# Reordering the jobs of a batched spectral solver and moving one addition of its updates from TensorE to VectorE

## The edit

The list of jobs is reordered. Group 0 is formed, group 1 is formed, and group 0 runs its first four sweeps by itself. Then the mid of group 0 is cut into four parts, each followed by one sweep of group 1; the mid of group 1 into four parts, each followed by one of the second four sweeps of group 0; the final of group 0 into four parts with the second sweeps of group 1; and the final of group 1 into eight parts with the eight sweeps of group 2, whose mid comes between the fourth and the fifth. The gather and reset ahead of a run of sweeps become a job of their own (pivot). In a sweep TensorE no longer adds the old matrix and ScalarE no longer copies the sum: VectorE computes old * mask - PSUM and writes it to the matrix. In the final stage the result's matmuls take two neighbouring operands at once (128 columns instead of twice 64), with one more copy by GpSimd, and go over the four frequencies in the inner loop.

```diff
 def order():
 
-    out = [("form", 0), ("form", 1)]
+    a, b, c = 0, 1, 2
+    out = [("form", a, 0), ("pivot", a, 0), ("form", b, 0)]
+    out += [("sweep", a, k) for k in range(LB)] + [("pivot", b, 0)]
+    for k in range(LB):
+        out.append(("mid", a, k))
+        if k == LB - 1:
+            out.append(("pivot", a, LB))
+        out.append(("sweep", b, k))
+    for k in range(LB):
+        out.append(("mid", b, k))
+        if k == LB - 1:
+            out.append(("pivot", b, LB))
+        out.append(("sweep", a, LB + k))
+    for k in range(LB):
+        out.append(("final", a, k))
+        if k == LB - 1:
+            out += [("form", c, 0), ("pivot", c, 0)]
+        out.append(("sweep", b, LB + k))
     for k in range(2 * LB):
-        for g in (0, 1):
-            out.append(("sweep", g, k))
-            if k == LB - 1:
-                out.append(("mid", g))
-            if k == 2 * LB - 1 and g == 0:
-                out += [("final", 0), ("form", 2)]
-    for k in range(2 * LB):
-        out.append(("sweep", 2, k))
-        if k == 0:
-            out.insert(len(out) - 1, ("final", 1))
-        if k == LB - 1:
-            out.append(("mid", 2))
-    out.append(("final", 2))
-    return out
+        if k == LB:
+            out += [("mid", c, 0), ("pivot", c, LB)]
+        out += [("final", b, k), ("sweep", c, k)]
+    return out + [("final", c, 0)]
...
-    for g in range(LB):
-        less[:, g] = -np.eye(P) * (i // (2 * B) != g)[:, None]
-    c["less"] = less.reshape(P, LB * P)
+    c["mask"] = i[:, None] // (2 * B) != np.arange(LB)[None]
...
-        z_t = work.rearrange("p a f n -> p (a f n)")[:, 0:2 * QUAD * L].rearrange("p (a f n) -> p a f n", a=2, f=QUAD)
+        z_and_q = work.rearrange("p a f n -> p (a f n)")[:, 0:4 * QUAD * L].rearrange("p (a f n) -> p a f n", a=2, f=QUAD)
...
+            elif kind == "pivot":
+                jobs.append((kind, g, k, 0, 0))
...
-                where += list(quads_of(g))
-                jobs.append((kind, g, 0, at, len(where)))
+                qs, parts = list(quads_of(g)), parts_of[kind, g]
+                where += qs[len(qs) * k // parts:len(qs) * (k + 1) // parts]
...
+                    def copy_beside(m):
+                        if m >= 2:
+                            pool.wait_ge(S["y_done"], m - 1)
+                        pool.tensor_copy(z_and_q[:, m % 2, :, L:2 * L], M[:, home(final_quads[m]), :, :]).then_inc(S["q_beside"], 1)
...
+                    for at, (kind, g, k, lo, hi) in enumerate(jobs):
+                        if kind == "pivot":
                             for t in GROUPS[g]:
-                                reset(set_job_at[g, 0, t])
+                                reset(set_job_at[g, k, t])
                         elif kind == "sweep" and k % LB != LB - 1:
                             for t in GROUPS[g]:
                                 reset(set_job_at[g, k + 1, t])
                         elif kind == "mid":
-                            pool.wait_ge(S["upd_copied"], 2 * jobs[jobs.index((kind, g, k, lo, hi)) - 1][4])
-                            if finals_before(kind, g):
-                                pool.wait_ge(S["y_done"], finals_before(kind, g))
+                            pool.wait_ge(S["upd_copied"], swept(g, LB - 1))
+                            if before("final", at):
+                                pool.wait_ge(S["y_done"], before("final", at))
                             for m in range(lo, hi):
                                 copy_p(m)
                                 if m > lo:
                                     store_part(m - 1)
                             store_part(hi - 1)
-                            for t in GROUPS[g]:
-                                reset(set_job_at[g, LB, t])
                         elif kind == "final":
-                            pool.wait_ge(S["s_done"], mids_before(kind, g))
-                            pool.wait_ge(S["upd_copied"], 2 * [j for j in jobs if j[:3] == ("sweep", g, 2 * LB - 1)][0][4])
-                            for m in range(lo, hi):
-                                copy_q(m)
-                                if m > lo:
-                                    store_y(m - 1)
+                            done = mid_quads[0:before("mid", at)]
+                            pool.wait_ge(S["s_done"], len(done))
+                            for n in range(2):
+                                pool.wait_ge(S[f"part_stored{n}"], 16 * len([q for q in done if q % 2 == n]))
+                            pool.wait_ge(S["upd_copied"], swept(g, 2 * LB - 1))
+                            for m in range(lo, hi, 2):
+                                two = range(m, min(m + 2, hi))
+                                for n in two:
+                                    copy_q(n)
+                                for n in two:
+                                    copy_beside(n)
+                                for n in two:
+                                    if n > lo:
+                                        store_y(n - 1)
...
-                            pe.wait_ge(S["upd_copied"], 2 * u)
+                            pe.wait_ge(S["upd_copied"], u)
                         for t in range(n):
                             for c in range(QUAD):
                                 rows = u_emb[quadrant(cls(p, c)), u % 2, t]
                                 ins = pe.matmul(psum[2 + c][:, L * t:L * t + L], rows.rearrange("p q r m -> p (q r m)"),
-                                                real_half(rows), start=t == 0, stop=False)
+                                                real_half(rows), start=t == 0, stop=t == n - 1)
                         ins.then_inc(S["upd_done"], 1)
 
-                    def add(u):
-                        q, n, p, sj = sweep_units[u]
-                        for c in range(QUAD):
-                            piv = cls(p, c)
-                            ins = pe.matmul(psum[2 + c][:, 0:L * n].rearrange("p (t n) -> p t n", n=L),
-                                            K["less"][:, P * piv:P * piv + P], M[:, home(q):home(q) + n, c, :],
-                                            start=False, stop=True)
-                            if c % 2:
-                                ins.then_inc(S["added"], 1)
...
+                        pe.wait_ge(S["q_beside"], m + 1)
                         if m >= 2:
                             pe.wait_ge(S["y_copied"], m - 1)
                         bank = psum[2 + m % 2][:, 0:2 * C].rearrange("p (r n) -> p r n", r=2)
                         as_columns = K["ident"].rearrange("p (q r i) -> p r q i", q=LB, r=2)
+                        for r in range(2):
+                            for f in range(QUAD):
+                                lhs = x_turned[:, m % 2, f, :] if r else part_in[:, m % 2, f, NB:2 * NB]
+                                pe.matmul(bank[quadrant(f), r, :], lhs, z_and_q[:, m % 2, f, :], start=r == 0, stop=False)
                         for f in range(QUAD):
-                            h = quadrant(f)
-                            pe.matmul(bank[h, :, 0:L].rearrange("p r (q i) -> p r q i", q=LB), part_in[:, m % 2, f, 0:NB],
-                                      as_columns, start=True, stop=False)
-                        for f in range(QUAD):
-                            h = quadrant(f)
-                            for r in range(2):
-                                lhs = x_turned[:, m % 2, f, :] if r else part_in[:, m % 2, f, NB:2 * NB]
-                                pe.matmul(bank[h, r, 0:L], lhs, z_t[:, m % 2, f, :], start=False, stop=False)
-                                ins = pe.matmul(bank[h, r, L:], lhs, M[:, home(final_quads[m]), f, :], start=False, stop=r == 1)
+                            ins = pe.matmul(bank[quadrant(f), :, 0:L].rearrange("p r (q i) -> p r q i", q=LB), part_in[:, m % 2, f, 0:NB],
+                                            as_columns, start=False, stop=True)
                         ins.then_inc(S["y_done"], 1)
...
-                            if jobs[j - 1][0] != "sweep":
-                                settle(j)
+                            settle(j)
                             apply(lo)
                             turn_u(lo)
                             for u in range(lo, hi):
@@ -1022,22 +1030,22 @@
                                 update(u)
                                 if u + 1 < hi:
                                     turn_u(u + 1)
-                                add(u)
                         elif kind == "mid":
                             settle(j)
                             form_b(lo)
                             turn(lo)
-                            form_b(lo + 1)
+                            if lo + 1 < hi:
+                                form_b(lo + 1)
                             solve_b(lo)
                             for m in range(lo, hi):
                                 if m + 1 < hi:
                                     turn(m + 1)
```

(116 more changed lines are left out.)

## What the kernel has to compute

```python
def cal_wfft_ortho(weight, n, cout, cin):
    vfft = transpose(rfft2(weight, s=(n, n), norm='ortho'), (2, 3, 0, 1))
    vH = conj(swapaxes(vfft, -1, -2))
    wfft = vH @ vfft
    wfft = wfft + 1e-05 * mean(diagonal(wfft)) * eye
    return I - 2.0 * (vfft @ solve(wfft, vH))

def reference(x, weight, bias):            # x: (32, 128, 32, 32) f32, weight: (128, 127, 3, 3)
    v = group_norm(x, G=32)
    xfft = rfft2(pad(v, 1), norm='ortho')  # per frequency: (cin, batch)
    zfft = cal_wfft_ortho(weight, 34, 128, 127) @ xfft
    z = irfft2(zfft, norm='ortho')[:, :, 1:-1, 1:-1] + bias[:, None, None]
    return x + z
```

## The kernel as it stood

| what | before |
| --- | --- |
| median of the runs | 4632.53 us |
| lowest and highest run | 4618.93 and 4641.57 us |
| time of the profiled execution | 4624.4 us |
| its span | 4622.3 us |
| mean granted TensorE clock | 0.834 |
| TensorE matmul busy | 3435.1 us (74%) |
| VectorE busy | 1680.7 us (36%) |
| ScalarE busy | 1439.2 us (31%) |
| GpSimd busy | 617.0 us (13%) |

### Its profile

The page is one execution under the profiler, slowest core; times in us unless marked ns, Lnnn a source line. Parts: engine busy times, 40 slices in busy tenths (PEclk is TensorE's granted clock), DMA queues, the critical chain, the costliest instruction groups (busy, mean ns, idle before and its releaser), DMA issues. The chain is left out here.

```text
span 4622.3 us, 103785 instructions
## 1 busy us (share of the span) xinstructions
PE 3435.1 (74%) x45917; PEld 2577.0 (56%) x45917; DVE 1680.7 (36%) x4071; ACT 1439.2 (31%) x2979; POOL 617.0 (13%) x1186
## 2 busy tenths in 40 slices
PE   6848488888989889888887788775368424737667
PEld 3548245555767567655556766773246313637667
DVE  3356089998000500089992003003420364001222
ACT  2313134444333433344442223222223212211111
POOL 3300000000222122200002221220002000210000
PEclk6679689999999999989998889787789767866666
DMA  5351410000333133300002221220013000223332
GB/s 163 84 117 14 89 32 2 2 2 8 65 71 72 29 70 67 74 4 2 2 2 59 80 71 32 75 82 24 1 23 68 20 1 1 70 70 105 113 113 86
DMA packets 289645, 238.49 MB, mean 52 GB/s; under 512 B 218328, under 2 KB 231768, under 8 KB 288360
## 3 DMA queue, kind: packets, MB, share of 16 engines
q1 hardware_dynamic: 257952, 149.07, 13.6%
q0 software_dynamic: 31248, 82.79, 6.0%
HBM read 128.38 MB, written 103.28 MB: 50 GB/s over the span
## 5 line engine op out<-in xcount | busy, mean ns | idle before, releaser
L1207 DVE STREAM_TRANSPOSE arena<-arena 128x1024 f32<-128x1024 f32 (+1 forms) x24 | 25.6, 1068 | 1934.9 <-ACT arena L1068 1932.6
L898 PE MATMUL psum<-arena 128*128 128x448 f32 (+1 forms) x1280 | 562.6, 583 | 0.0
L869 PE MATMUL psum<-arena 32*32 32x64 f32 x9280 | 185.2, 233 | 370.9 <-DVEq L1265 367.3
L1237 DVE TENSOR_TENSOR arena<-arena 128x192 f32<-128x192 f32 (+7 forms) x720 | 442.6, 615 | 24.8
L869 PEld LDWEIGHTS psum<-arena 32*32 32x32 f32 x9280 | 157.7, 116 | 498.2 <-DVEq L1265 329.8
L1092 ACT ACTIVATE arena<-psum 128x896 f32<-128x896 f32 (+1 forms) x320 | 303.1, 947 | 360.3 <-PE psum L898 360.3
L898 PEld LDWEIGHTS psum<-arena 128*128 128x128 f32 x1280 | 250.7, 197 | 275.3 <-issue 273.7
L1232 DVE TENSOR_TENSOR arena<-arena 128x960 f32<-128x960 f32 (+2 forms) x600 | 395.3, 692 | 12.4
L890 PE MATMUL psum<-arena 32*128 32x64 f32 x9280 | 302.1, 275 | 49.8 <-ACT arena L1092 48.6
L890 PEld LDWEIGHTS psum<-arena 32*128 32x128 f32 x9280 | 284.0, 191 | 84.7 <-issue 83.5
L768 POOL COPY arena<-arena 128x464 f32<-128x464 f32 x160 | 98.0, 658 | 1730.2 <-ACT arena L1068 1730.2
(11 more groups left out here) (128 smaller groups left out, 5936.7 us busy)
## 6 DMA issues: line engine op xcount, KB each, us to landing
kept<-arena POOLq DMA_DIRECT2D x145, 256.0 KB, 2.8
arena<-kept SPq DMA_DIRECT2D x145, 256.0 KB, 3.0
xhat<-arena SPq DMA_DIRECT2D x32, 580.0 KB, 13.0
yhat<-arena POOLq DMA_DIRECT2D x290, 64.0 KB, 2.5
arena<-yhat SPq DMA_DIRECT2D x64, 272.0 KB
arena<-x SPq DMA_DIRECT2D x8, 2048.0 KB, 10.1
arena<-x SPq DMA_DIRECT2D x32, 512.0 KB, 14.9
out<-arena POOLq DMA_DIRECT2D x32, 512.0 KB, 6.3
```

Source lines behind the costliest of these rows:

```text
L869: ins = pe.matmul(psum[0][h, L * t:L * t + L], ce[h, sj % NCE, slot + t, :], M[h, home(q) + t, c, :], start=True, stop=True)
L898: ins = pe.matmul(psum[2 + c][:, 0:L * n].rearrange("p (t n) -> p t n", n=L), K["less"][:, P * piv:P * piv + P], M[:, home(q):home(q) + n, ...
L1237: link(dve.tensor_tensor(rest, rest, pr[:, :, h], op))
```

## Expected

Sweeps were bound by VectorE and TensorE together, coupling and last stage by TensorE with VectorE idle. From the first sweep the terms sum to 2930 us against 3440, about 510 less: 4120 us, range 3990 to 4270.

## Timing with the edit

The edit saved 11.0% of the run time.

The changed kernel takes 4123.93 us (median; 4115.37 to 4134.38), before 4634.6 us (4618.93 to 4641.57) on the same chip: ratio 0.8903, 95% interval [0.8869, 0.8937], so about 511 us less. The profiled execution's span is 4128.3 us at a mean granted clock of 0.747 (before 4622.3 us at 0.834).

The account below looks back on a forecast made before the run.

Parts of the forecast that it names:

- the paired sweeps: Alternating sweeps before: VectorE busy 46.7 and TensorE 43.6 of 50 us, so hardly anything can be taken from one engine alone.
- an addition: Sweeps: VectorE's four additions of the old matrix take about 2.5 us a unit, priced from a 558 ns PSUM row.
- a unit: Sweeps: update and addition follow one another, so each of 160 units takes about 5 us.
- a sweep of eight: Sweeps: eight units with VectorE adding take 42 us, where a paired sweep before came out at about 66 us.
- Four bare sweeps of group 0: Start of the solver: four sweeps of group 0 alone, with exposed factorisations, take 380 us.
- Eight quarters of coupling with sweeps: Coupling of groups 0 and 1: each quarter about 100 us with its start, over a factorisation; with sweeps 8 x 145 = 1160 us.
- Group 2's coupling: Group 2's coupling, a term of its own in the sum: 200 us.
- Four quarters of last stage with sweeps: Group 0's last stage: a quarter about 65 us, over a factorisation; with sweeps, group 2's forming 35 us besides, 460 us.
- Group 2's sweeps over the eighths: Eight factorisations of one set, about 47 us, each over an eighth of a last stage, with half sweeps: 560 us.
- The last stage at the end: Group 2's last stage, closing the sum: 135 us.
- its waits on kept data: Last stage: its own matmuls shrink, but its waits on kept data would grow; no size given.

## Review

### Why the total came out as forecast, though its parts did not

**The main cause.** The 511 us are in the main two gains. 333 us (4457 to 4124) come from the new order and VectorE's addition together, and from neither alone. About 145 us come from an exchange of two calls inside the coupling, by which the Schur step of a quad (schur) is issued ahead of the forming of the quad after next (form_b): 141 us when made alone in the kernel before, 148 us when undone in the changed one. The steps as ratios to the kernel before: 0.9684 [0.9656, 0.9712] with the exchange, 0.963 [0.9593, 0.9667] with the last stage's wide matmuls as well, 0.8903 with order and addition too. The step between the first two, 25 us, is not clear of noise: their intervals overlap. The measured square, as ratios to the kernel before, with the exchange and the wide matmuls in all four:

| | TensorE adds | VectorE adds |
| --- | --- | --- |
| sweeps of the groups alternate (old list) | 0.963 | 1.043 |
| staggered over quarters (new list) | 0.9627 | 0.8903 |

Moving the addition costs 370 to 390 us in the old list (one run, 4831 us) and brings about 333 us in the new one. Changing the list brings nothing while TensorE adds and 707 us when VectorE does.

**How the two need each other.** Times from the first sweep to the end of the last stage, read from the first and last matmul of every job in the traces (group 2's sweeps with the wait ahead of each; us):

| | before | old list, TensorE adds | new list, TensorE adds | old list, VectorE adds | after |
| --- | --- | --- | --- | --- | --- |
| 16 sweeps of groups 0 and 1 | 1098 | 1088 | 1255 | 1509 | 925 |
| 8 sweeps of group 2 and waits | 611 | 616 | 358 | 552 | 308 |
| coupling, 145 quads | 939 | 791 | 840 | 803 | 842 |
| last stage, 145 quads | 739 | 707 | 752 | 714 | 758 |

In the alternating list VectorE was busy 94.06 of 100 us with factorisations alone:

```profile
1000.00:1100.00 100.00, 86.33 (x1473) 53.58 (x1470) 94.06 (x199) 45.89 (x58) 8.14 (x12) 0.93 0.01 2
```

This is the kernel before. VectorE's queue takes the additions of a sweep behind its factorisation and ahead of the next one, so TensorE waited 1161 us for factorisations in the old list with VectorE's additions, and the sweeps cost 421 us more (1088 to 1509). The page "DVE: scalar operands, raw-bit mode, write accounting and state across instructions" of the Trainium skill says in its section 5, "Flops that outlive an instruction", that this queue "is one in-order queue"; the trace agrees, since the additions of no sweep run inside a factorisation: with the old list and VectorE adding, a sweep's 32 additions stand in a row from 783.7 to 820.8 us, and the factorisation's 149 instructions follow to 888.9 us.

The new list puts the factorisations beside the coupling and the last stage, which take nothing from VectorE. That by itself, with TensorE still adding, gives group 2 258 us (616 to 358), but costs 167 us in groups 0 and 1, where the first four sweeps now stand bare (470 us in a row), and 94 us in the coupling and the last stage, which start and drain 22 times instead of six. The sum is 3 us. What it does bring is sweeps in which VectorE is idle. There the addition can leave TensorE, where it took 3.5 us a unit: the 16 sweeps fall from 1255 to 925 us.

**Point by point.**

- The prediction read the paired sweeps as limited by both engines, so that little can be taken from one alone. Borne out by the square.
- It put an addition at 2.5 us a unit (measured 2.8), a unit at 5 us and a sweep of eight at 42 us. Measured: 39.7 to 49.5 us for most, but 57.0 and 58.4 us for two, in which the granted clock was 0.50 and 0.53.
- Four bare sweeps of group 0: forecast 380 us, measured 379.
- Eight quarters of coupling with sweeps: forecast 1160 us, measured 1055. This is the step that failed: it priced a quad of coupling at the old 6.2 us, a quarter at 100 us, and took the exchange of two calls for nothing. A quarter took 84.9 us on average, and 97.7 us with the exchange undone. Group 2's coupling, forecast at 200, took 163 us, and 191 us with the exchange undone.

  The exchange works by a wait. The turn of a quad (L926, L937) needs ScalarE's copy of that quad's form. In ScalarE's queue this copy stands behind the copies of the schur before it, which wait for schur to end. Before, the form was issued ahead of schur, so that between schur's end and the turn TensorE had only a solve to do (L938, L949), and it stood idle until the copy was done. Now form and solve both lie there, and the copy is done in time: 792 instead of 678 instructions fit in 50 us. The two timelines below show a quad each, first of the kernel before, then of the changed one. ScalarE's lines are the first copy of schur's result (L1122, L1121) and the last copy of the form (L1100, L1099).

```profile
1202.00 1.13 PE L938 MATMUL psum<-arena 128*128 128x96 f32 x8
1203.55 0.71 PE L926 MATMUL psum<-arena 128*128 128x256 f32 x2 [0.42 <-ACT arena L1100]
...
1208.16 1.13 PE L938 MATMUL psum<-arena 128*128 128x96 f32 x8
...
1208.29 0.37 ACT L1122 COPY arena<-psum 128x256 f32<-128x256 f32 x1 [2.97 <-PE psum L970]
...
1209.24 0.42 ACT L1100 COPY arena<-psum 128x256 f32<-128x256 f32 x1
...
1209.71 0.71 PE L926 MATMUL psum<-arena 128*128 128x256 f32 x2 [0.42 <-ACT arena L1100]
```

```profile
3000.78 1.13 PE L949 MATMUL psum<-arena 128*128 128x96 f32 x8
3001.75 0.63 PE L937 MATMUL psum<-arena 128*128 128x256 f32 x2
...
3004.96 0.63 PE L858 MATMUL psum<-arena 128*32 128x256 f32 x8
...
3005.21 0.37 ACT L1121 COPY arena<-psum 128x256 f32<-128x256 f32 x1 [1.78 <-PE psum L981]
...
3005.96 1.13 PE L949 MATMUL psum<-arena 128*128 128x96 f32 x8
...
3006.35 0.39 ACT L1099 COPY arena<-psum 128x256 f32<-128x256 f32 x1
...
3006.93 0.63 PE L937 MATMUL psum<-arena 128*128 128x256 f32 x2
```

  Each line gives the start and the length. From one solve (L938, L949) to the next it is 6.16 us before and 5.18 us after, 0.98 us less; from the solve to the turn (L926, L937) 1.55 and 0.97 us, since the second turn starts before the solve's last matmul has ended, where the first came 0.42 us after it. The other 0.40 us lie between the turn and the next solve.
- Four quarters of last stage with sweeps: forecast 460 us, measured 514. A quarter was put at 65 us and took 76 on average; at the 5.1 us a quad that the prediction had read from the kernel before, 14.5 quads make 74 us. The sweeps beside them took 49 us on average instead of 42.
- Group 2's sweeps over the eighths: forecast 560 us, measured 633. The factorisation took the forecast 47 us, but begins about 4 us after TensorE has started on the eighth, and three of the eight sweeps ran at the clock of 0.50, 29 us instead of 23. The last stage at the end: forecast 135, measured 146.
- These errors have the other sign than those of the coupling, and the two kinds cancelled: the terms as measured add up to 2923 us against a forecast of 2930 (in the trace 2935 us pass from the first sweep's first matmul to the last stage's last one). The time was met, but not by the right terms, and that was luck.
- The prediction said that the last stage's matmuls shrink and that its waits on kept data would take the gain back. The matmuls shrank: the three lines that sum the result fell from 520 us of busy time (215.8 + 213.4 + 90.5) to 216 (135.8 + 80.6 us). The waits on the kept data did not grow (141.5 us against 164.3 us). With the old narrow matmuls put back into the changed kernel the stage took 805 us instead of 758, yet the kernel was no slower (4100 against 4124 us). 34 of those 47 us lie in the eighths, and there they gained nothing: TensorE waited 105.7 us for group 2's factorisations, against 56.7 with the narrow matmuls. From the start of an eighth to the sweep behind it 51.6 us pass on average with the wide matmuls and 50.0 with the narrow ones, though the eighth's own work is 38.6 and 42.9 us, because VectorE's factorisation ends last in both. In the quarters (304 us against 314 together) and in the last 29 quads (146 us against 149) the wide matmuls brought little, at a lower granted clock.

A quarter of the last stage in the changed kernel, and a window over about the same quads with the old narrow matmuls:

```profile
2098.00:2169.00 71.00, 56.28 (x504) 49.50 (x504) 67.03 (x145) 18.96 (x55) 22.50 (x53) 0.64 0.24 68
```

```profile
2120.00:2180.00 60.00, 46.31 (x636) 42.85 (x636) 56.46 (x136) 17.15 (x50) 19.47 (x36) 0.87 0.27 80
```

Fewer matmuls, about the same busy share (79% and 77%), a granted clock of 0.64 instead of 0.87: the matmuls that were left became longer (L996, the solve of the last stage, 379 ns, before 333 ns). With the old list and TensorE adding, the kernel has 0.9684 with the narrow matmuls and 0.963 with the wide ones, so there they may bring half a per cent; in the staggered list they bring none.

### What to carry to other kernels

Ask, of each piece of work that moves to another engine, what that engine's queue holds at that very moment: an idle share of 64% over the whole kernel said nothing about the sweeps, where it was 6%. Where an engine's load and another's alternate by stage, stagger two independent groups first and move the work after; either step alone can be worth nothing or less. Work taken off one engine in a stage that waits for another comes back as waiting: in the eighths of the last stage 34 us less of matmul work came with 49 us more of wait for factorisations. And price a change in issue order too: one wait of 0.42 us a quad in the list of waits stood for 1.0 us a quad, because without it the matmuls on both sides of it overlap.

### What the runs showed of the hardware

Equal stretches of work can be granted different clocks, and take different times. In the changed kernel, two sweeps of group 1 with the same 944 matmul instructions (the windows leave out their edges):

```profile
2292.00:2347.00 55.00, 53.06 (x908) 39.95 (x904) 17.73 (x28) 12.73 (x20) 2.53 (x5) 0.50 0.02 8
2425.00:2465.00 40.00, 32.82 (x858) 24.49 (x860) 20.39 (x32) 12.61 (x20) 2.15 (x4) 0.87 0.02 6
```

The first ran at 1.2 GHz throughout and took 57.0 us, the second mostly at 2.4 GHz and took 42.2 us. Both follow a quarter of the last stage (78 us at 0.68, 71 us at 0.67). With the last stage's narrow matmuls put back into the changed kernel, the sweep in the first one's place took 39.9 us:

```profile
2312.00:2350.00 38.00, 30.06 (x869) 22.55 (x872) 17.73 (x28) 12.64 (x20) 2.16 (x4) 0.96 0.02 7
```

The page "TensorE: Matmul & The Clock Gate" of the Trainium skill says in Part 1 that "the default state is throttled, and activity releases the throttle". Two rows agree: 0.50 while TensorE was idle from 725 to 750 us, and 1.00 while it was busy all of the time from 1175 to 1225 us. The row from 2292 to 2347 us does not: busy 53 of 55 us, and the clock stayed at 0.50. Which of two such sweeps gets which clock differs from run to run: the four bare sweeps at the start took 379 us at 0.67 in the changed kernel and 407 us at 0.58 in the one with the narrow matmuls put back, which differ in nothing up to there. The mean granted clock over a whole execution was lower with the wide matmuls in every run (0.741 to 0.747, against 0.763 to 0.785). What that cost the staggered kernel in time stays open.
